# Message windows of 96 rows in place of 128 in a three-layer graph network

### Which function is being tuned?

```python
def _mean_agg(x, src, dst, n):
    msg_sum = jax.ops.segment_sum(x[src], dst, num_segments=n)
    cnt = jax.ops.segment_sum(jnp.ones((src.shape[0], 1), x.dtype), dst, num_segments=n)
    return msg_sum / jnp.maximum(cnt, 1.0)

def _sage_conv(x, src, dst, Wl, bl, Wr):
    agg = _mean_agg(x, src, dst, x.shape[0])
    return agg @ Wl.T + bl + x @ Wr.T

h = jnp.maximum(_layernorm(x, axis=-1), 0.0)
h = _sage_conv(h, src, dst, Wl0, bl0, Wr0)
h = jax.nn.relu(_batch_norm(h, gamma0, beta0))
h = _sage_conv(h, src, dst, Wl1, bl1, Wr1)
h = jax.nn.relu(_batch_norm(h, gamma1, beta1))
h = _sage_conv(h, src, dst, Wl2, bl2, Wr2)
x = x + jax.nn.log_softmax(h, axis=-1)
```

### What was edited?

A window has 96 rows (`SPAN`) on the first path: the load, the compare and the product take 96 partitions. The second path keeps windows of 128. The flag for the second path is now raised by any block with more than 96 edges, where it was raised by one with more than 128.

```diff
+    SPAN = 96
...
+        def window_rows(with_more):
+            return P if with_more else SPAN
...
-                        sp.dma_start(win[:, u, 0:W + 1], y_dram[l][bass.ds(start, P), :]).then_inc(n.win[u], 16)
+                        sp.dma_start(win[0:span, u, 0:W + 1], y_dram[l][bass.ds(start, span), :]).then_inc(n.win[u], 16)
...
+                    k = window_rows(with_more)
...
-                                    pe.matmul(ps[0:q, j * W:(j + 1) * W], sel_r[:, v, j, 0:q], part[:, v, 0:W],
+                                    pe.matmul(ps[0:q, j * W:(j + 1) * W], sel_r[0:k, v, j, 0:q], part[0:k, v, 0:W],
...
-                                pe.matmul(ps[0:q, j * W:(j + 1) * W], sel[:, v, j, 0:q], win[:, u, 0:W],
+                                pe.matmul(ps[0:q, j * W:(j + 1) * W], sel[0:k, v, j, 0:q], win[0:k, u, 0:W],
...
+            dve.tensor_scalar(wide[:, :], more_f[:, :], float(SPAN), None, ALU.is_gt)
...
-            more_step(dve.tensor_tensor(late[:, :], late[:, :], more_f[:, :], ALU.add), 7)
+            more_step(dve.tensor_tensor(late[:, :], late[:, :], wide[:, :], ALU.max), 7)
...
-                            dve.tensor_copy(win_hi[:, v, :], win[:, u, 0:W]).then_inc(s_hi, 1)
-                        ins = dve.tensor_scalar((sel_r if SPLIT[l] else sel)[:, v, :, :], node_of_col[:, :, :],
-                                                block_base[:, bass.ds(i, 1)], win[:, u, W:W + 1], ALU.add, ALU.is_equal)
+                            dve.tensor_copy(win_hi[0:k, v, :], win[0:k, u, 0:W]).then_inc(s_hi, 1)
+                        ins = dve.tensor_scalar((sel_r if SPLIT[l] else sel)[0:k, v, :, :], node_of_col[0:k, :, :],
+                                                block_base[0:k, bass.ds(i, 1)], win[0:k, u, W:W + 1], ALU.add, ALU.is_equal)
...
-                            ins = dve.tensor_tensor(win_lo[:, v, :], win[:, u, 0:W], win_hi[:, v, :].bitcast(F32), ALU.subtract)
+                            ins = dve.tensor_tensor(win_lo[0:k, v, :], win[0:k, u, 0:W], win_hi[0:k, v, :].bitcast(F32), ALU.subtract)
```

More of the change, by code:

```diff
@@ L133, in gnn_kernel @@
         late = sb("late", [1, BLOCKS])
-        before_f = sb("before_f", [1, BLOCKS])
+        wide = sb("wide", [1, BLOCKS])
         before_i = sb("before_i", [1, BLOCKS], I32)
@@ L540, in load_rows, with load_window @@
                     two_blocks(sp, x if l == 0 else z_dram[l - 1], rows_in, K_IN[l], i, u, n.loaded[u // 2])
-                def load_window(slots):
+                def load_window(slots, span):
                     def load(i, u, t, v, w):
@@ L556, in _ @@
                 passes(sp, apart, [(0, STORE[l], store_messages), (None, AHEAD * EVERY + WINDOW[l], messages_stored)],
-                       lambda with_more: [two((10, 8, 10)[l], load_rows), windowed((6, 5, 8)[l] if with_more else WINDOW[l], load_window(window_slots(with_more)), with_more), two(0, store_blocks)],
+                       lambda with_more: [two((10, 8, 10)[l], load_rows), windowed((6, 5, 8)[l] if with_more else WINDOW[l], load_window(window_slots(with_more), window_rows(with_more)), with_more), two(0, store_blocks)],
                        all_stored)
```

### What does the profiler show before the change?

How to read it: one execution, slowest core, us unless ns; L and a number is a source line. 1 busy time by engine, 2 the same in 40 slices (tenths; PEclk the granted TensorE clock), 3 DMA queues, 4 the chain that set the end, 5 groups by cost and what they waited for, 6 DMA issues and landing times.

```text
span 3173.4 us, 100430 instructions
## 1 busy us (share of the span) xinstructions
PE 2903.6 (91%) x21392; PEld 2712.9 (85%) x21393; DVE 2751.3 (87%) x9676; ACT 2786.5 (88%) x8719; POOL 1103.0 (35%) x1105
## 2 busy tenths in 40 slices
PE   1899999999999799999999999997998988998888
PEld 0677777777777699999999999996998888888888
DVE  3899999999999599999999999996777777777777
ACT  0899999999999599999999999995898988888888
POOL 2322222222220344444444444412343334333331
PEclk8899999999999899999999999998999999999999
DMA  1688888888888588888998899885999999999998
GB/s 40 203 256 257 256 255 260 256 259 255 258 262 255 182 278 279 278 280 278 282 279 280 281 280 281 279 270 160 287 294 277 281 277 280 280 284 278 284 277 258
DMA packets 613212, 824.72 MB, mean 260 GB/s; under 512 B 56870, under 2 KB 384804, under 8 KB 613092
## 3 DMA queue, kind: packets, MB, share of 16 engines
q1 hardware_dynamic: 572164, 707.54, 71.4%
q0 software_dynamic: 40928, 115.88, 13.2%
HBM read 502.24 MB, written 320.96 MB: 259 GB/s over the span
## 4 chain that ended last, share of the span: by engine, by line
PE 54%; DMA 19%; SPq 10%; issue 8%; ACT 4%; DVE 4%; POOL 1%; ACTq 0%; DVEq 0%; POOLq 0%
PE ps_z L770 17%; DMA y<-y_sb 12%; PE ps_t L732 8%; PE ps_z L778 8%; PE ps_z L751 7%; PE ps_z L747 6%; PE ps_m L770 4%; SPq L546 4%; SPq L465 3%; DMA win<-y 3%; DMA rows_in<-z 3%; SPq L547 2%; PE ps_m L732 2%; PE ps_m L778 2%; ACT y_sb L873 1%
## 5 line engine op out<-in xcount | busy, mean ns | idle before, releaser
L861 ACT ACTIVATE n_hT<-ps_t,shift_c,scale_c 128x256 f32<-128x256 f32 x1564 | 836.0, 567 | 161.9 <-PE ps_t L732 158.4
L778 PE MATMUL ps_z<-wT,n_hT 128*128 128x128 f32 (+1 forms) x4692 | 821.8, 312 | 0.2 <-ACT n_hT L861 0.2
L778 PEld LDWEIGHTS ps_z<-wT,n_hT 128*128 128x128 f32 x4692 | 683.4, 193 | 42.4 <-ACT n_hT L861 0.6
L633 POOL DMA_INDIRECT edge_rows<-z,idx_ring x392 | 572.6, 1461 | 241.0 <-POOL idx_ring L629 167.3
L751 PE MATMUL ps_z<-win,sel 128*128 128x256 f32 (+1 forms) x3128 | 648.1, 330 | 0.0
L629 POOL COPY idx_ring<-src_col 128x2 int32 (+1 forms) x294 | 176.0, 599 | 1186.9 <-DVE e_h_rows L1091 515.7
L732 PE MATMUL ps_t<-ident,rows_in 128*128 128x128 f32 x3128 | 476.9, 275 | 86.2 <-DMA rows_in<-z 85.4
L1164 DVE TENSOR_TENSOR acc_sq<-acc_sq,z_sq 128x512 f32<-128x512 f32 (+1 forms) x782 | 529.4, 677 | 6.5 <-ACT z_sq L884 6.1
L882 ACT ACTIVATE z_sb<-ps_z 128x512 f32<-128x512 f32 (+1 forms) x782 | 478.5, 612 | 43.6 <-PE ps_z L770 33.2
L751 PEld LDWEIGHTS ps_z<-win,sel 128*128 128x128 f32 x3128 | 473.7, 192 | 24.6
L884 ACT ACTIVATE z_sq<-ps_z 128x512 f32<-128x512 f32 (+1 forms) x782 | 481.5, 616 | 0.0
(11 more groups left out here) (174 smaller groups left out, 6296.1 us busy)
## 6 DMA issues: line engine op xcount, KB each, us to landing
z<-z_sb SPq DMA_DIRECT2D x390, 512.0 KB
rows_in<-z SPq DMA_DIRECT2D x390, 512.0 KB
win<-y SPq DMA_DIRECT2D x782, 128.5 KB
y<-y_sb SPq DMA_DIRECT2D x196, 257.0 KB, 4.4
rows_in<-in_x SPq DMA_DIRECT2D x195, 256.0 KB
w_raw<-in_x POOLq DMA_DIRECT2D x195, 256.0 KB
out_dram<-z_sb SPq DMA_DIRECT2D x195, 256.0 KB
win<-y SPq DMA_DIRECT2D x391, 64.5 KB
```

The lines of the kernel that those rows point to most:

```text
L633: pool.indirect_dma_start(out=edge_rows[:, u, a * K_IN[l]:(a + 1) * K_IN[l]], out_offset=None, in_=source, in_offset=bass.IndirectOffsetOn ...
L778: mm = pe.matmul(ps[0:q, j * W:(j + 1) * W], r.hT_sb[:, v, c, j, 0:q], wT[:, 2 * l + (kind == "n"), c, 0:W], start=(kind == "e" and j == 0 ...
L861: ins = act.activation(r.hT_sb[:, v, c, :, 0:q], a, ACT.Relu, bias=shift_c[:, l - 1, c:c + 1], scale=scale_c[:, l - 1, c:c + 1], accum_out ...
```

### How long did it take before?

| what | value |
|---|---|
| time, median of 3 runs (lowest, highest) | 3171.28 us (3168.85, 3175.16) |
| the profiled execution: its own time, span | 3175.07 us, 3173.4 us |
| busy: PE, PEld, DVE, ACT, POOL | 91%, 85%, 87%, 88%, 35% |
| DMA | 613212 packets, 824.72 MB, mean 260 GB/s |
| window loads of layers 0 and 1 | 782, 128.5 KB each |
| window loads of layer 2 | 391, 64.5 KB each |
| L751 PE MATMUL ps_z<-win,sel (all its shapes) | 3128, 330 ns each |
| L1136 DVE TENSOR_SCALAR sel, 128x256 (layers 0 and 2) | 782, 407 ns each |

### Faster or slower?

Faster: a run takes 0.77% less time than it did.

The kernel with windows of 96 rows took 3142.73 us in the median of 5 runs (3140.43 to 3150.55), and the kernel before 3168.85 us in 5 runs (3165.05 to 3175.16), three of which are those of the table before. The ratio is 0.9923, with a 95% interval of 0.9903 to 0.9943: 26 us faster by the medians, 18 to 31 us by the interval (0.0057 and 0.0097 of 3169 us). The prediction was 3151 us, within 3130 to 3168 us. Of the 8 us between forecast and measurement, 2 are the time it started from (3171 in place of 3169 us), and 6 are gain.

A forecast was written before the change was run, and what follows sets the result against it. The prediction took TensorE to bound layer 1, message-store landings under DMA load layer 2, and mostly TensorE, with some window landings, layer 0. Sum: 3171 - 15 (layer 2) - 5 (layer 0) = 3151 us, between 3130 and 3168 us.

The forecast's parts named there:

- narrower compares and products give nothing: Window compares on VectorE keep 256 elements per row, estimated unchanged; a 96-row product was taken to cost what 128 rows do.
- Layer 1 gains nothing: Layer 1: TensorE is busy 940 of 940 us and its products get no cheaper with 96 rows, so 0 us.
- Layer 2 gains 15 us: Layer 2: fewer window packets shorten a chain of waits set by latency under load, giving most of 20 us: 15 us.
- layer 0 gains 5: Layer 0: window landings a tenth shorter give 8 us, part of which turns into TensorE's own time: 5 us.
- an estimate of 20 us of engine time: Layer 2: 391 x 32 removed packets at 26 ns over 16 engines, 20 us; 49 us at the mean packet cost.
- window landings as 8.7% of the chain of waits: Layer 0: landings of window loads make 8.7% of its chain of waits, some 78 us.
- The price of a packet: DMA queue: 63 ns per packet on average, or 26 ns for 516 bytes by share of bytes.
- layer 2 is paced by the latency of message stores: Layer 2: 41.9% of the chain of waits runs through message-store landings, which the SyncE queue waits for.
- an earlier landing of the stores under a lighter load: Layer 2: store latency depends on load, so fewer packets shorten the chain; otherwise the time stays near 3168 us.
- The feared way to be slower: A block with over 96 edges makes every layer do its messages alone first, ending near 4500 us; chance 4%.

### Why was the prediction right?

**The main cause.** The gain comes from the lighter load on the DMA engines, by 37536 packets and 32 MB of 825. With only the loads at 96 rows, and compare and product at 128, the kernel had the ratio 0.9931 to the kernel before; with only compare and product at 96 rows it had 1.0009 (0.9994 to 1.0023). The whole change has 0.9923, from 3168.85 to 3142.73 us.

**That narrower compares and products give nothing** was right. The product took 329 ns on 96 rows and 330 on 128, the compare 402 and 407 ns, and in layer 1 the same within 3 ns. The forecast read this from a weight load with 80 rows in the last block, 141 ns against 143 with 128 rows.

**Layer 1 gains nothing** was right within what can be told. TensorE was busy for 940 of 940 us before and after, and the layer took 1139.1 and 1135.8 us in the two traces, though its DMA share fell from 0.89 to 0.85. Narrow windows in layer 1 alone were not run. What narrow loads everywhere gave (0.69%), less layer 0 alone (0.21%) and layer 2 alone (0.44%), leaves some 0.04% or 1 us for it, by an estimate from these three ratios that can be off by 9 us.

**Layer 2 gains 15 us, layer 0 gains 5** was right in size, and the two traces alone would have denied it. They show 9 us in layer 2 and 20 in layer 0. With 96 rows in layer 2 alone the time fell by 14 us (9 to 18), and with 96 rows in layer 0 alone by 7 us (2 to 11). The sum of 21 us lies within the interval of the whole, 18 to 31 us; its median of 26 us is 6 us more than the 20 that were forecast. The sizes are in part luck. The 15 us were three quarters of an estimate of 20 us of engine time, chosen and not derived. The 5 us rest on window landings as 8.7% of the chain of waits in layer 0, and that share is no steady figure: two other traces with windows of 128 rows loaded in layer 0 had 0.8% and 4.3%.

**The price of a packet.** The forecast took 26 ns for a packet of 516 bytes and 63 ns as the mean. The removed packets, two thirds of them of 1028 bytes, took 47 ns each (42 ns by the same sum from two runs on one chip, one with 128 rows loaded and one with 96). In layer 2, 14 us for 391 x 32 packets on 16 engines are 18 ns of engine time each, less than either. Most of the engine time that was freed, 111 us over the run, did not reach the end.

**Why so little of it did.** The forecast said that layer 2 is paced by the latency of message stores, and this was shown. The SyncE queue issues everything in order. It issued a message store, and two blocks later stood and waited until the store had landed, some 5.5 us after its issue; the two window loads and the row transfers behind that wait came late for that reason. Six blocks between store and wait, with all work on the messages moved ahead by as much and no byte removed, made the kernel 64 us faster (ratio 0.9789, 0.9775 to 0.9803): the queue's wait went from 70.0 us of an 800 us stretch out of the list, and the engines moved 302 GB/s in place of 282. So a DMA share of 93% was not a ceiling. The smaller windows left this wait where it was: over all traces it was 56.1 to 70.0 us with windows of 128 rows and 56.4 to 72.4 us with 96. That they leave the wait in place fits the small gain. The forecast let layer 2 gain by an earlier landing of the stores under a lighter load, and this is not shown.

**How the lighter load acts in layer 0** was seen only in part beforehand. The forecast counted window landings as 8.7% of the chain of waits. VectorE waited 32.0 us for windows there, and 20.3 us after the change; with the narrow loads alone it was 21.7 us, with the narrow compare and product alone 30.6 us, but 28.4 us with narrow windows in layer 0 alone. The window loads of layer 0 (100 to 1000 us) landed after a median 2.7 and 2.8 us with 96 rows, and 3.0 and 3.3 us with 128, in the four traces that show it. With windows of 128 rows issued four blocks earlier (and the work on the messages with them), VectorE's wait for them went too, and layer 0 from its first product on took 12.6 us less than in a run on the same chip with the loads at their old place. So the layer pays for late windows, and smaller ones landed earlier by these medians. TensorE's wait for what VectorE makes also fell between the two first traces, from 46.6 to 24.3 us, but it was 23.9 us in a run that still loads 128 rows, so it does not belong to the change.

**The feared way to be slower**, a block with more than 96 edges, did not happen: every window compare of the run has 96 rows.

**What stays open.** How the lighter load makes layer 2 some 14 us shorter was not shown. Whether the gain goes by bytes, by packets or by the queue's own issue was not separated. The issue of a window load of layer 2 took 335 ns in place of 346, at most 391 x 11 ns = 4.3 us in a layer. In layer 2 the landings of the message stores on the chain had a mean of 5.55 us in the kernel before and 5.40 us after (61 and 73 of them), 0.15 us for each of 98 stores, about 15 us; but the three other traces with 128 rows in layer 2 gave 5.42 to 5.46 us and the two others with 96 rows 5.37 and 5.49 us, so the traces alone do not carry this size.

### What carries over to other kernels?

A wait for a landing on a queue that issues everything in order holds up all that is issued behind it. Look for such a wait on the chain, and put the store further ahead of it, before bytes are trimmed: here that was worth 64 us and a quarter of the window traffic 26 us. The DMA engines' busy share does not say that they are the limit. Two single traces do not divide a gain of 1% among stages: a wait that halved between them was as short in a run that still loads 128 rows. A change made in one stage alone, and timed, divides it better, but even there a layer that nobody had touched was 8.5 us shorter in one case, so an unchanged kernel on the same chip and the layers' own lengths are needed beside it.

### What did the runs show of the hardware that was not expected?

The same kernel before took 3168.85, 3147.18 and 3171.91 us in the median on its different occasions, the second on another chip than the last, a spread of 0.8% that is as large as the effect; only times on one chip were compared. The clock that TensorE was granted in the first 100 us also differed from one execution to another, 0.75 in the kernel before and 1.00 after, but 0.74 and 1.00 in two other runs that both load windows of 128 rows, so it is not put down to the change.

A transfer of one size landed later where the engines were busiest. The row gathers of layer 2 (last number: median us to landing; 2250 to 3050 us), in the kernel before at a DMA share of 0.94, after at 0.93, and with the message stores earlier at 0.98:

```profile
edge_rows<-z,idx_ring POOLq DMA_INDIRECT x165, 4.9
```

```profile
edge_rows<-z,idx_ring POOLq DMA_INDIRECT x166, 4.5
```

```profile
edge_rows<-z,idx_ring POOLq DMA_INDIRECT x172, 5.6
```

The Trainium skill ("DMA: Bandwidth & Descriptors", section "Latency and other measured facts") says that a lighter load on HBM means a smaller fixed cost of a transfer; only the step to 0.98 agrees with this in direction. Over all traces the gathers took 4.5 to 4.7 us at a share of 0.93 and 4.5 to 4.9 us at 0.94, which is no difference. The share tells how busy the engines are, and the load on HBM itself was not measured.
